# A two-stage transformer tower: second layer norm on stacked chunks, residual kept as rows, all chosen expert weights by transfers, loads reordered

## The diff under test

Second layer norm: the centered sums of both chunks go to the two halves of the partitions of one bank, `ps[b][1]` chunk 0, so that square, variance, Ln, Exp and the multiply run once over 128 partitions in place of twice over 64, and `ffn_in` reads the two row halves. Residual: in place of a copy `h2` with features on partitions and identity matmuls in `ffn_out`, sixteen matmuls per batch (`residual_in`, `residual_out`) build token rows in `ps[b][0]` chunk 1; VectorE adds the output bias and keeps them in `resid`, and the last copy to SBUF becomes an addition. The count of safe lanes goes into the same bank and semaphore as `ends_in_out`. All of the chosen weights for batch 1, chunk 0 are moved by GpSimd's transfers in place of its copies. All four expert loads come ahead of the second half of batch 1's input; `rid` is loaded by GpSimd; ScalarE issues nine small loads after its first two copies. In TensorE's list, `variance(1)` stands ahead of `experts(6)` and `experts(7)`, and both chunks' attention output of batch 1 stands behind the second layers of batch 0. Declarations of semaphores are left out of the diff.

```diff
--- before.py
+++ after.py
@@ -90,7 +90,7 @@
...
         woT = sb("woT", [HID, DM])
-        bob = sb("bob", [DM, 1])
+        bob = sb("bob", [128, DM])
         onecol = sb("onecol", [128, 1])
...
@@ -102,7 +102,7 @@
...
         cr = [sb(f"cr{b}", [128, L]) for b in range(B)]
-        h2 = [cr[b][0:DM, :] for b in range(B)]
+        resid = [sb(f"resid{b}", [128, HL]) for b in range(B)]
         ends = sb("ends", [128, B, 244])
...
@@ -212,7 +212,6 @@
...
         def _(sp):
 
-            sp.dma_start(rid[:, :], route.rearrange("(a n) -> a n", a=1)).then_inc(ld["s_rid"], 16)
             sp.dma_start(cst[0:4 * RIF, C_DFT:C_DFT + 4 * PATCH], const[0:4 * RIF, C_DFT:C_DFT + 4 * PATCH]
...
@@ -240,12 +239,10 @@
...
             load_x(1, 0)
-            load_experts(0)
-            load_experts(1)
+            for k in range(4):
+                load_experts(k)
             load_x(1, 1)
             load_last(1)
-            load_experts(2)
-            load_experts(3)
 
...
@@ -275,6 +272,7 @@
...
             early_groups, late_groups = list(range(1, GB, 2)), list(range(GB, GB + GB // 2))
+            load("s_rid", rid[:, :], route.rearrange("(a n) -> a n", a=1))
             pool.wait_ge(ld["s_rid"], 16)
...
@@ -289,7 +287,7 @@
...
             load("s_ffnw", bib[:, :], bi.rearrange("(p a) -> p a", a=1))
-            load("s_ffnw", bob[:, :], bo.rearrange("(p a) -> p a", a=1))
+            load("s_ffnw", bob[:, :], bo.rearrange("(a n) -> a n", a=1).broadcast_to([128, DM]))
             steps = [0]
...
             def step(ins):
@@ -331,7 +329,7 @@
...
             for g in late_groups:
-                pool.tensor_copy(wsel[:, g:g + 1, :, :], wexp[:, bass.ds(late[g], 1), :, :]).then_inc(s_sel[1][0], 1)
+                pool.dma_start(wsel[:, g:g + 1, :, :], wexp[:, bass.ds(late[g], 1), :, :]).then_inc(s_sel[1][0], 16)
 
...
         def _(act):
@@ -340,12 +338,6 @@
...
             act.dma_start(xlast[CH:128, 0, :], x[0, :, T - 1, :]).then_inc(ld["s_x01"], 16)
-            for to, src in ((wx[:, :], w_x), (wdt[:, :], w_dt), (bdt[:, :], b_dt.rearrange("(p a) -> p a", a=1))):
-                act.dma_start(to, src).then_inc(ld["s_attw"], 16)
-            act.wait_ge(s_set, 1)
-            for q in (0, 32, 64):
-                act.dma_start(brest[q:q + NE, :, :], br.rearrange("l e h -> e l h")).then_inc(ld["s_bias"], 16)
-                act.dma_start(brest[q + NE:q + NE + 1, :, :], bs.rearrange("l s h -> s l h")).then_inc(ld["s_bias"], 16)
             steps = [0]
...
             def step(ins):
@@ -359,6 +351,15 @@
...
                     act.activation(weff_to(h, 0), weff_from(h, 0), ACT.Copy).then_inc(s_weff, 1)
...
+            def small_loads():
...
+                for to, src in ((wx[:, :], w_x), (wdt[:, :], w_dt), (bdt[:, :], b_dt.rearrange("(p a) -> p a", a=1))):
+                    act.dma_start(to, src).then_inc(ld["s_attw"], 16)
+                act.wait_ge(s_set, 1)
+                for q in (0, 32, 64):
+                    act.dma_start(brest[q:q + NE, :, :], br.rearrange("l e h -> e l h")).then_inc(ld["s_bias"], 16)
+                    act.dma_start(brest[q + NE:q + NE + 1, :, :], bs.rearrange("l s h -> s l h")).then_inc(ld["s_bias"], 16)
 
             def decay_rates():
...
@@ -454,20 +455,19 @@
...
 
-            def norm2(b, c):
-                act.wait_ge(s_z2, at(b, c))
-                act.activation(half(slot(b, K0), c)[64:128, :], half(ps[b][1], c)[64:128, :], ACT.Square).then_inc(s_sq2, 1)
+            def square2(b):
+                act.wait_ge(s_z2, b + 1)
+                act.activation(half(slot(b, K0), 0), half(ps[b][1], 0), ACT.Square).then_inc(s_sq2, 1)
...
+            def rstd2(b):
+                t = half(slot(b, K3), 0)
+                act.wait_ge(s_var2, b + 1)
+                act.activation(t, half(ps[b][0], 0), ACT.Ln, bias=ceps[:, 0:1]).then_inc(s_ln2, 1)
+                act.wait_ge(s_ln2, b + 1)
+                act.activation(t, t, ACT.Exp, scale=-0.5).then_inc(s_rstd2, 1)
...
+            def relu_in(b, c):
                 act.wait_ge(ld["s_ffnw"], 32)
-                act.activation(half(h2[b], c)[0:DM, :], half(ps[b][1], c)[0:DM, :], ACT.Identity, bias=bob[:, 0:1]).then_inc(s_h2, 1)
...
-            def rstd2(b, c):
-                t = half(slot(b, K1), c)[64:128, :]
-                act.wait_ge(s_var2, at(b, c))
-                act.activation(t, half(ps[b][0], c)[64:128, :], ACT.Ln, bias=ceps[64:128, 0:1]).then_inc(s_ln2, 1)
-                act.wait_ge(s_ln2, at(b, c))
-                act.activation(t, t, ACT.Exp, scale=-0.5).then_inc(s_rstd2, 1)
...
-            def relu_in(b, c):
                 act.wait_ge(s_wi, at(b, c))
...
@@ -483,6 +483,7 @@
...
             weights()
+            small_loads()
             tokens(0, 0)
...
@@ -512,18 +513,16 @@
...
             swish(1)
-            norm2(0, 0)
+            square2(0)
             softplus(1, 1)
-            norm2(0, 1)
+            rstd2(0)
             softplus(1, 0)
-            rstd2(0, 0)
             decay(1, 1)
-            rstd2(0, 1)
             rdecay(1, 1)
             decay(1, 0)
+            relu_in(0, 0)
             rdecay(1, 0)
             end_decay(1)
-            relu_in(0, 0)
             relu_in(0, 1)
...
@@ -532,10 +531,8 @@
...
             relu(0, 1, 1)
-            norm2(1, 0)
-            norm2(1, 1)
-            rstd2(1, 0)
-            rstd2(1, 1)
+            square2(1)
+            rstd2(1)
             relu_in(1, 0)
...
@@ -656,17 +653,14 @@
...
             def ends_in_out(b):
 
+                pe.wait_ge(s_safe, 2 * b + 2)
                 pe.wait_ge(s_q, 2 * b + 2)
+                for k in range(2):
+                    mm(ps[b][0][0:1, 144:145], safe[:, 2 * b + k:2 * b + k + 1], onecol[:, :], start=k == 0, stop=k == 1)
                 mm(ps[b][0][:, 0:TL], bc(wx[:, RK + 1:RK + 2], [DI, 128]), u[b][:, LR:L], start=True, stop=True)
...
                    ).then_inc(s_T, 1)
...
-            def safe_lanes(b):
-                pe.wait_ge(s_safe, 2 * b + 2)
-                for k in range(2):
-                    last = mm(ps[b][0][0:1, HL:HL + 1], safe[:, 2 * b + k:2 * b + k + 1], onecol[:, :], start=k == 0, stop=k == 1)
-                last.then_inc(s_cnt, 1)
 
             def general(b):
...
@@ -681,23 +675,43 @@
...
 
-            def attention_out(b, c):
+            def attention_out(b):
 
                 pe.wait_ge(s_yt, b + 1)
-                mm(half(ps[b][1], c), c_ic, tok[b][:, HL * c + 1:HL * c + 1 + HL], start=True, stop=False)
-                pe.wait_ge(s_yg, at(b, c))
-                mm(half(ps[b][1], c), wout[:, :, :], half(slot(b, K1), c), start=False, stop=True).then_inc(s_z2, 1)
...
-            def variance2(b, c):
-                pe.wait_ge(s_sq2, at(b, c))
-                mm(half(ps[b][0], c)[64:128, :], c_bd[64:128, 64:128], half(slot(b, K0), c)[64:128, :],
-                   start=True, stop=True).then_inc(s_var2, 1)
...
-            def ffn_in(b, c):
-                pe.wait_ge(s_h2, at(b, c))
-                pe.wait_ge(s_xn2, at(b, c))
-                mm(half(ps[b][1], c), wiT[64:128, :], half(slot(b, K2), c)[64:128, :], start=True, stop=True
-                   ).then_inc(s_wi, 1)
+                to = [half(ps[b][1], 0)[64 * c:64 * c + 64, :] for c in range(2)]
+                for c in range(2):
+                    mm(to[c], c_cc, tok[b][:, HL * c + 1:HL * c + 1 + HL], start=True, stop=False, skip_group_check=True)
+                for c in range(2):
+                    pe.wait_ge(s_yg, at(b, c))
+                    last = mm(to[c], wout[:, 1, :], half(slot(b, K1), c), start=False, stop=True, skip_group_check=True)
+                last.then_inc(s_z2, 1)
...
+            def residual_in(b):
...
+                pe.wait_ge(s_q, 2 * b + 2)
+                to = half(ps[b][0], 1)
+                for i in range(8):
+                    mm(to[:, DM * i:DM * i + DM], tok[b][:, 128 * i + 1:128 * i + 129], c_ic[:, 0:DM],
+                       start=i == 0, stop=False, skip_group_check=True)
...
+            def residual_out(b):
...
+                pe.wait_ge(s_yg, 2 * b + 2)
+                to = half(ps[b][0], 1)
+                for i in range(8):
+                    last = mm(to[:, DM * i:DM * i + DM], slot(b, K1)[:, 128 * i:128 * i + 128], wout[:, 0, :],
+                              start=False, stop=True, skip_group_check=True)
+                last.then_inc(s_rs, 1)
...
+            def variance2(b):
+                pe.wait_ge(s_sq2, b + 1)
+                mm(half(ps[b][0], 0), c_bd, half(slot(b, K0), 0), start=True, stop=True).then_inc(s_var2, 1)
...
+            def ffn_in(b):
+                pe.wait_ge(s_xn2, b + 1)
+                for c in range(2):
+                    rows = slice(64 * c, 64 * c + 64)
+                    mm(half(ps[b][1], c), wiT[rows, :], half(slot(b, K2), 0)[rows, :], start=True, stop=True).then_inc(s_wi, 1)
 
             def ffn_layer(b, c, l):
...
@@ -711,12 +725,14 @@
...
```

(83 more changed lines are left out.)

## What the kernel has to compute

```python
h = tok(x, W)                                        # (2, 1024, 64)
h = h + attn(layernorm(h), ...)                      # selective scan, then gate, then @ W_out
h = h + ffn(layernorm(h), ...)

def layernorm(x, axis=-1, eps=1e-05):
    m = jnp.mean(x, axis=axis, keepdims=True)
    v = jnp.var(x, axis=axis, keepdims=True)
    return (x - m) / jnp.sqrt(v + eps)

def ffn(x, route_id, Wi, bi, Wr, br, Ws, bs, Wo, bo):   # 64 groups of 32 tokens, one expert of 16 each
    h = jax.nn.relu(flat @ Wi.T + bi)
    for l in range(2):
        shared = (jnp.einsum('nd,shd->snh', h, Ws[l]) + bs[l][:, None, :]).mean(axis=0)
        routed = jnp.zeros_like(h)
        for e in range(16):
            ye = h @ Wr[l, e].T + br[l, e]
            routed = routed + jnp.where((route == e)[:, None], ye, 0.0)
        h = jax.nn.relu(shared + routed + h)
    return h @ Wo.T + bo
```

## The kernel as it stood

| what | value |
|---|---|
| median of 3 runs | 123.44 us (122.1 to 124.33) |
| the profiled execution | 121.57 us |
| its span in the trace | 119.8 us |
| mean granted clock of TensorE | 0.881 |
| busy: TensorE, VectorE, ScalarE, GpSimd | 104.8, 60.6, 60.1, 42.0 us |
| chain that ended last: TensorE, transfers, VectorE, ScalarE | 43%, 17%, 16%, 11% |

### One profiled run, no edit

One profiled execution on the slowest core, in us unless ns is written; L12 is line 12 of the kernel. 1 busy time (PEld: TensorE's weight loads), 2 busy tenths in 40 slices (PEclk: granted clock), 3 DMA queues, 4 the chain that ended last, 5 costly groups with the idle time before them and its releaser, 6 DMA issues.

```text
span 119.8 us, 1989 instructions
## 1 busy us (share of the span) xinstructions
PE 104.8 (88%) x627; PEld 56.4 (47%) x627; DVE 60.6 (51%) x119; ACT 60.1 (50%) x95; POOL 42.0 (35%) x64
## 2 busy tenths in 40 slices
PE   6969899559999999584999929999999999999990
PEld 2253244124365464332443204626656387967790
DVE  2006011349627999997820399999832260122411
ACT  0006011554499599877198999823407854032100
POOL 0000399818640993009990089950000000000000
PEclk9995899999999999999999985555899985599975
DMA  2999999999999000007999610045640002100012
GB/s 52 213 210 248 190 160 210 227 230 220 191 163 266 18 0 0 0 3 229 310 315 303 204 54 0 0 158 194 219 138 0 0 0 49 28 16 5 0 44 44
DMA packets 19179, 14.70 MB, mean 123 GB/s; under 512 B 5501, under 2 KB 18496, under 8 KB 19168
## 3 DMA queue, kind: packets, MB, share of 16 engines
q1 hardware_dynamic: 15752, 10.51, 39.5%
q0 software_dynamic: 1216, 2.72, 7.9%
q10 hardware_dynamic: 2200, 1.35, 5.9%
HBM read 7.75 MB, written 0.52 MB: 69 GB/s over the span
## 4 chain that ended last, share of the span: by engine, by line
PE 43%; DMA 17%; DVE 16%; ACT 11%; issue 6%; POOL 2%; SPq 1%; DVEq 1%
DMA xs<-in_x 9%; DMA cst<-shape_constants 8%; PE ps L625 6%; PE ps L726 6%; PE ps L749 5%; PE ps L745 4%; PE ps L689 3%; DVE xs L975 2%; PE ps L642 2%; PE ps L687 2%; DVE xs L990 2%; PE ps L735 2%; ACT xs L419 2%; PE ps L721 2%; DVE xs L953 2%
## 5 line engine op out<-in xcount | busy, mean ns | idle before, releaser
L574 PE MATMUL ps<-xs,weff 128*128 128x512 f32 x32 | 14.3, 596 | 0.6 <-DMA xs<-in_x 0.6
L308 POOL TENSOR_TENSOR wrn<-wrn,wsh 128x512 f32<-128x512 f32 x8 | 12.3, 1532 | 5.9 <-DMA wrn<-in_L_ffn_Wr 5.5
L334 POOL COPY wsel<-wexp 128x256 f32 x16 | 10.2, 685 | 6.6 <-issue 6.6
L476 ACT ACTIVATE xs<-ps 128x512 f32<-128x512 f32 x8 | 4.8, 597 | 13.7 <-PE ps L726 13.7
L331 POOL DMA_DIRECT2D wsel<-wexp x16 | 8.6, 539 | 8.2 <-ACT wexp L377 8.0
L773 PE MATMUL ps<-warm 128*128 128x512 bf16 x26 | 10.3, 564 | 1.2 <-DVE warm L866 1.2
L726 PE MATMUL ps<-wsel,xs 128*32 128x128 f32 x256 | 10.7, 320 | 0.0
L1079 DVE COPY xs<-ps 128x512 f32<-128x512 f32 x6 | 4.2, 692 | 11.8 <-PE ps L735 11.6
L574 PEld LDWEIGHTS ps<-xs,weff 128*128 128x128 f32 x32 | 5.8, 190 | 7.7 <-issue 7.7
L625 PE MATMUL ps<-xn,w_conv 64*128 64x512 f32 x32 | 7.4, 600 | 2.2 <-DVE xn L933 2.2
L384 ACT ACTIVATE tok<-ps 64x512 f32<-64x512 f32 x4 | 4.1, 1031 | 9.3 <-PE ps L574 9.3
(11 more groups left out here) (147 smaller groups left out, 200.8 us busy)
## 6 DMA issues: line engine op xcount, KB each, us to landing
wsel<-wexp SPq DMA_DIRECT2D x32, 128.0 KB, 2.4
xs<-in_x SPq DMA_DIRECT2D x6, 512.0 KB, 12.2
wrn<-in_L_ffn_Wr SPq DMA_DIRECT2D x4, 512.0 KB, 13.3
wsel<-wexp POOLq DMA_DIRECT2D x16, 128.0 KB, 3.5
xs<-in_x ACTq DMA_DIRECT2D x2, 512.0 KB, 7.5
out_tokens<-xs SPq DMA_DIRECT2D x4, 128.0 KB, 2.0
taps<-in_L_attn_conv_k POOLq DMA_DIRECT2D x1, 256.0 KB, 9.5
early<-in_L_tok_W ACTq DMA_DIRECT2D x2, 72.0 KB
```

The costliest lines, as they stand in the source:

```text
L308: pool.tensor_tensor(wrn[:, l, e:e + 4, :], wrn[:, l, e:e + 4, :], bc(wsh[:, l:l + 1, :], [HID, 4, HID]), ALU.add).then_inc(s_pre, 1)
L334: pool.tensor_copy(wsel[:, g:g + 1, :, :], wexp[:, bass.ds(late[g], 1), :, :]).then_inc(s_sel[1][0], 1)
L476: act.activation(half(slot(b, K1), c), half(ps[b][0], c), ACT.Relu).then_inc(s_r1 if l == 0 else s_r2, 1)
L574: last = mm(half(ps[b][0], k), weff[:, q, :, :], xs[:, b, 8 * k:8 * k + 8, V * q:V * q + V], start=q == 0, stop=q == 3)
```

## Timing with the edit

Change in run time: -10.2%.

| | before | after |
|---|---|---|
| median | 123.09 us (122.1 to 124.33) | 110.37 us (110.05 to 112.04) |
| ratio, 95% interval | | 0.898 (0.890 to 0.907) |
| span of the profiled execution | 119.8 us | 108.8 us |
| mean granted clock of TensorE in it | 0.881 | 0.984 |
| TensorE busy | 104.8 us | 92.6 us |

The prediction was 113.7 us with a range of 110.0 to 118.5, so the time lies near the range's low end.

The account below looks back on a forecast made before the run. VectorE was taken to bound the kernel from 67.6 to 87.4 us, then TensorE to 117 us. Terms -2 -7.5 -2.1 +1.3 +1 = -9.3, plus 0.4 saved at the start, took 123.4 to about 113.7 us, range 110.0 to 118.5.

Parts of the forecast that it names:

- Side by side on the array: In attention_out(0), ahead of batch 1's scan: two stacked 64-column outputs run concurrently, bringing first_in(1) forward by about 1.9 us.
- The gated product 2 us earlier: Up to VectorE's release of batch 1's attention output at 87.4 us: the gated result comes about 2 us earlier.
- less 1.3 us for variance(1): variance(1) waits for the square with experts(6) and (7) behind it, and ScalarE's Ln behind their copies: plus 1.3 us.
- Minus 7.5 between the release and batch 1's first layer: TensorE's 15.6 us from last gated product to batch 1's first layer: work moved ahead and concurrency leave 8 us.
- Minus 2.1 in the tail: In the tail, the identity matmuls of the residual disappear: minus 2.1 us.
- Plus 1 us for half-clock stretches: TensorE, no place named: half-clock stretches may cost 1 us.
- 0.4 us saved at the start: At the start, 0.4 us saved; the later small loads should land before the 9.4 us constant load TensorE awaits.
- The rival that would have made the kernel slower: ScalarE-issued weights and GpSimd's bias rows queue behind 4 MB of loads, holding convolution and experts 12 us; about 126 us; 0.03.

## Looking back

### Why the prediction was right in its total and wrong in its parts

**The main cause.** The changed kernel is 12.7 us faster (123.09 to 110.37) for two reasons. The larger is smaller work and a better order on TensorE: at a like granted clock the change gives 6.5 to 7.4 us, as the kernel before took 116.54 to 117.48 us in the executions at 0.957 or 0.958 and the changed one 110.05 at 0.966. The rest, 5 to 6 us, goes with TensorE's clock, which is 0.984 in the changed kernel's trace and 0.881 in that of before. That part is inferred from executions at different clocks and from stretches of the traces; no run changed the clock alone and recovered it.

The two traces, 11.0 us apart, give the same picture (my estimate from the stretches below). The clock gave back 2.2 and 1.8 us behind the release of batch 1's gated product and cost 1.7 us at conv(1). Work and order are the other 8.7 us. Less the 1.7 us at conv(1) that is 7.0, within the 6.5 to 7.4 above.

**Why the sum lay 3.3 us too high, and still in the range.** Up to the release I had 1.1 us saved (2.0 and 0.4, less 1.3), and it was 0.1. From there to batch 1's first layer I had 7.5 and it was 7.0, in the tail 2.1 and it was 3.9, and I had 1.0 added for the clock. So two stretches were put 1.5 us too well and the rest 2.8 us too badly. That these partly cancel is luck. The remaining 1.7 us is that the executions of the kernel before lie above its traced one (121.57).

**Side by side on the array: right.** I said that two 64-column outputs, one above the other, would run together. The four attention matmuls of batch 0 took 3.6 us one after the other in the kernel before, and the new ones take 1.08 and 1.03 us for each pair. The Trainium skill, "TensorEngine Tiling (Array Packing)", section Key Properties, has it that "Different tiles can execute LdWeights and Matmul in parallel"; the trace agrees, with 1.08 us for two matmuls of 512 columns.

**The gated product 2 us earlier, less 1.3 us for variance(1): the cost was mis-sized.** The product came at 87.35 in place of 87.43. The shortening itself was there: with variance(1) alone put back in its old place, conv(1) to release took 29.05 us, against 31.86 before, so 2.8 us less. But the new place of variance(1) took it back. I had that cost in the sum at 1.3 us; undone alone it gave 2.85 us (110.37 to 107.52). By the traces, 1.25 us of it is ScalarE's Ln standing behind two copies of experts, as I had argued. The 1.7 us that I missed is the clock: TensorE idled 2.75 us ahead of conv(1), its clock fell (0.69 granted from 56.5 to 62 us), and the convolution took 5.40 in place of 3.70 us.

**Minus 7.5 between the release and batch 1's first layer: right in size, wrong in make-up.** That stretch went from 15.36 to 8.34 us, 7.0 less. The layers, the turn and the centering input that now run ahead of the release are 4.0 us of it by their rows in the chain of the kernel before (the last of these rows is the centering input):

```profile
88.55 0.23 PE ps L721 x4
88.78 1.01 PE ps L726 x32
89.79 0.33 PE ps L721 x4
90.12 1.01 PE ps L726 x32
91.13 0.59 PE ps L735 x4
91.72 0.86 PE ps L687 x2
```

About 2.2 us are clock: the last part, from ffn_in to the first layer, takes 5.06 us in the kernel before, and 2.85 in a trace of the same kernel with only the attention output of batch 1 moved behind the second layers of batch 0, which has full clock there. The remaining 0.8 us is the identity matmuls (1.85 us when put back into the changed kernel) and concurrency, net of 2.15 us in which TensorE now waits on or covers Ln, Exp and the multiply. With the old order put back in the changed kernel the time rose by 4.65 us to 115.02 by the medians, and by 2.2 us at a like mean clock; in its trace TensorE waited 2.23 us and ran the next matmuls at half speed.

**The order by itself is a part of it.** In the kernel before, with only the two calls of batch 1's attention output moved, the median fell from 123.03 to 120.62 us with ranges that overlap, and the fastest executions differ by 0.6 us (116.84 and 116.27). Its one trace shows more: from the release to the first layer it took 9.99 us in place of 15.36, of which 2.2 are clock and 3.2 the two layers and the turn that ran ahead of the release. Three of the four attention matmuls still stand behind the release there, one after the other. Why the times show so little of the 3.2 us is open. The start of conv(1), which lies anywhere from 54.25 to 57.22 us in five traces of kernels that are the same up to there, could hide it. My reading, argued and not shown, is that the order pays only when TensorE has time ahead of the release to take the work in.

**Minus 2.1 in the tail: right for the matmuls, short by the clock.** The tail went from 14.17 to 10.26 us, 3.9 less. The identity matmuls are 2.1 of it, as I had said: put back into the changed kernel they lengthened the tail by 2.14 us. The other 1.8 us is clock, in two places of the chain before:

```profile
103.42 1.79 PE ps L726 x32
...
115.14 1.79 PE ps L749 x8
```

The first row is one layer's matmuls, which take 1.01 us at full clock, and the second the last output product, which takes 1.03 us elsewhere in the same chain. The kernel before with only the two calls moved has the first at full clock, the identity matmuls still in, and a tail of 12.76 us, so 1.4 us less.

**Plus 1 us for half-clock stretches: the wrong sign on balance.** This term and the clock's part in the tail make the sum too high. I added the clock as a cost of the change. It did cost 1.7 us at conv(1), but behind the release it was a gain of about 4 us (2.2 and 1.8). The profile before showed its low clock in the open: 0.65 granted from 68 to 87.4 us, behind a wait of 2.38 us, and 0.85 and 0.80 in the two stretches behind it. I read the durations of those rows and did not ask what the changed kernel would keep of them. The wait it does not keep: residual_in, ffn_in and residual_out (L694, L714, L702) fill 69.0 to 73.9 us without a pause. But that explains only the clock ahead of the release. The two falls behind it, near 99 us and in the last matmuls, have no wait ahead of them, and why the changed kernel is free of them is open.

**But one filled wait is not enough.** Filling just that wait in the kernel before with dummy matmuls brought the next matmuls, first_out(1), from 3.78 to 1.98 us, and the kernel took 122.5 us beside 121.51 for the kernel before on the same chip. From 68 to 87.4 VectorE sets the pace, so TensorE's clock is worth nothing there unless the time saved takes in work from behind the release; together with the reordered calls that kernel took 117.22 us. The Trainium skill, "TensorE: Matmul & The Clock Gate", Part 1, What's actually happening, describes a gate that is set by how busy the array has been of late. The filled wait and the 3.78 against 1.98 us agree with it. The fall near 99 us came behind matmuls without a pause, so no wait explains it.

**The loads: no gain.** I had 0.4 us saved at the start. The first tokens matmul came 1.5 us sooner (12.13 against 13.66), then TensorE waited 2.14 us for the second half of the input, and conv(0) started 0.3 us later (28.13 against 27.83). The rival that would have made the kernel slower, small loads landing late, showed only as 1.46 us in which GpSimd waited for the bias rows, off the path.

**What stays open.** Why the clock of the kernel before falls again near 99 us, where TensorE is busy without a wait (0.65 granted from 97 to 101 us and 0.50 from 101 to 105): it did so in both traces of the kernel before and in both with the filled wait, but not in the one with the order alone. It fell again in the last matmuls in all five. The identity matmuls are not enough for it, since it did not come with them in the changed kernel. How the 5 to 6 us of clock divide over the span could be read only for the two traced executions. The loads, the transfers of the chosen weights and the stacking were not run each by itself.

### What to carry to other kernels

Read the granted clock of each stretch beside its durations, and ask which waits of TensorE the change opens and which it closes: a wait of 2 to 3 us can cost its length again in the matmuls behind it. Where another engine sets the pace, filling such a wait gains nothing by itself. Moving work ahead of a wait pays for what is really moved out of the critical stretch (here 3.2 us in a trace), and cutting what stays behind is a saving of its own. And when a matmul is advanced in one engine's list, look at the list of the engine that reads its result: variance(1) was moved alone, and ScalarE's copies kept the Ln where it was.

### What the runs showed of the hardware

The same program is granted quite different clocks from execution to execution: the kernel before 0.881 to 0.958. Its four executions at 0.957 or 0.958 took 116.5 to 117.5 us, those at 0.881 to 0.884 took 120.5 to 123.0, and in between the mean clock does not order the times (123.78 at 0.902, 121.51 at 0.934). The changed kernel stayed at 0.966 to 0.984, within 110.05 to 112.04 us, in four executions.

A wait of the same length does not always bring the clock down. Ahead of conv(1) TensorE idled 2.75 us in the changed kernel and in that with the identity matmuls; the convolution took 5.40 us in the first and 3.71 in the second.

VectorE's operations are slower while GpSimd computes. In the kernel before, GpSimd's additions ran from 38.65 to 45.9 us, and the scan of batch 0's steps and two multiplies took 2.02, 1.46 and 1.65 us. In the changed kernel, where the earlier expert loads let GpSimd end at 40.0, the same three took 1.82, 0.74 and 0.69. Little of the saving reached the path: the copy that follows starts at 48.80 in place of 49.12 us, as TensorE's tokens(1, 1) then ends the wait.
